# Turning the first layer's perceptron round: weights stand in four column tiles and the pixels move

## The diff under test

The perceptron's first matrix now stands as weights, 64 rows by 32 columns, at four places: quarter q writes its hidden units to partitions 32q to 32q+31 of one bank, with 512 pixels moving. One bank holds one half of a band. ScalarE adds the bias and thresholds (`relu`) into SBUF; TensorE then takes 128 pixels at a time as weights and moves the second matrix, 4 columns wide, so that the sum over the hidden units is made in PSUM (`hidden_sums`). ScalarE adds the last bias and thresholds (`width`), and its `square` now holds the factor 20 and the 1. VectorE's and GpSimd's steps for the perceptron are gone, and two steps of VectorE's split of the widths come two units later.

```diff
-            def hidden(n, q):
+            def hidden(n, s):
+                if n:
                     pe.wait_ge(x_in[n], 16)
-                if n:
-                    pe.wait_ge(hmax_done, m if n > 1 else m - 1)
+                if n > 1:
+                    pe.wait_ge(relu_done, 2 * n + s)
+                for q in range(NQ):
+                    if n == 0:
+                        pe.wait_ge(x0_in[q], 16)
+                    mm = pe.matmul(hidden_bank(n, s)[HID * q:HID * q + HID, :], w1_sb[C * s:C * s + C, :],
+                                   band_input(n)[C * s:C * s + C, 512 * q:512 * q + 512], start=True, stop=True)
+                mm.then_inc(h_ready, 1)
+
+            def hidden_sums(n, s):
+
+                pe.wait_ge(relu_done, 2 * n + s + 1)
+                if n and s == 0:
+                    pe.wait_ge(stack_done[0], n)
                 for t in range(NT):
-                    c0 = 512 * q + 128 * t
-                    mm = pe.matmul(hidden_bank(n, q)[:, 64 * t:64 * t + 64], band_input(n)[:, c0:c0 + 128], w1_sb,
+                    mm = pe.matmul(ksum_ps[:, 2 * t + s:NV:2 * NT], h_sb[:, 128 * t:128 * t + 128], w2_sb,
                                    start=True, stop=True)
-                mm.then_inc(h_ready, 1)
+                mm.then_inc(ksum_ready, 1)
...
                     spread_r(n, q)
-                    for g in (2 * m, 2 * m + 1):
-                        if hidden_at(g):
-                            hidden(*hidden_at(g))
+                    if n + 2 < NBAND:
+                        if 1 <= q <= 2:
+                            hidden_sums(n + 2, q - 1)
+                        if q < 2:
+                            hidden(n + 2, q)
...
+            def relu(n, s):
+
+                act.wait_ge(h_ready, 2 * n + s + 1)
+                if n + s:
+                    act.wait_ge(ksum_ready, 2 * n + s)
+                act.activation(h_sb, hidden_bank(n, s), ACT.Relu, bias=b1_c).then_inc(relu_done, 1)
+
+            def width(n):
+
+                act.wait_ge(ksum_ready, 2 * n + 2)
+                if n:
+                    act.wait_ge(ksq_done, n)
+                act.activation(kb, ksum_ps, ACT.Relu, bias=b2_c).then_inc(k1_done, 1)
+
             def square(n):
 
-                act.wait_ge(k2_done, n + 1)
-                act.activation(ka, kb, ACT.Square, scale=float(4.5 ** -0.5)).then_inc(ksq_done, 1)
+                act.wait_ge(k1_done, n + 1)
+                if n:
+                    act.wait_ge(a_ready, n)
+                act.activation(ka, kb, ACT.Square, bias=rate_c, scale=20.0 * RATE).then_inc(ksq_done, 1)
...
             def band_steps(n):
                 for u in range(UB):
                     g = UB * n + u
-                    if u == 7 and n + 2 < NBAND:
-                        square(n + 2)
                     if g + 2 < UNITS:
                         weights(g + 2)
                     if u % 2 == 0 and g:
                         keep_r(g // 2 - 1)
+                    if u in (2, 4) and n + 2 < NBAND:
+                        relu(n + 2, u // 2 - 1)
+                    if u == 6 and n + 2 < NBAND:
+                        width(n + 2)
+                    if u == 7 and n + 2 < NBAND:
+                        square(n + 2)
...
-            def hidden_max(n, q):
-
-                m = NQ * n + q
-                dve.wait_ge(h_ready, m + 1)
-                if m >= 2:
-                    dve.wait_ge(ksum_done, m - 1)
-                dve.tensor_tensor(hm[:, m % 2].rearrange("p (t o) -> p t o", t=NT),
-                                  hidden_bank(n, q)[:, 0:256].rearrange("p (t o) -> p t o", t=NT),
-                                  nb1_sb.unsqueeze(1).to_broadcast([128, NT, 2 * HID]), ALU.max).then_inc(hmax_done, 1)
-
-            def hidden_sum(n, q):
-
-                m = NQ * n + q
-                dve.wait_ge(hw_done, m + 1)
-                dve.tensor_reduce(ksum[:, 2 * NT * q:2 * NT * q + 2 * NT],
-                                  hm[:, m % 2].rearrange("p (v o) -> p v o", o=HID), AX_X, ALU.add)\
-                   .then_inc(ksum_done, 1)
-
-            def width(n):
-
-                dve.wait_ge(ksum_done, NQ * n + NQ)
-                dve.tensor_scalar(kb, ksum, b2k_c, 0.0, ALU.add, ALU.max).then_inc(k1_done, 1)
-                yield
-                dve.wait_ge(k1_done, n + 1)
-                dve.tensor_scalar(kb, kb, 20.0, 1.0, ALU.mult, ALU.add).then_inc(k2_done, 1)
-                yield
...
-            def hidden_weigh(n, q):
-
-                m = NQ * n + q
-                pool.wait_ge(hmax_done, m + 1)
-                h = hm[:, m % 2].rearrange("p (t o) -> p t o", t=NT)
-                pool.tensor_tensor(h, h, w2_sb.unsqueeze(1).to_broadcast([128, NT, 2 * HID]), ALU.mult)\
-                    .then_inc(hw_done, 1)
```

More of the change, by code:

```diff
@@ L49 @@
 NP = (NV - VA) // VP
-FIRST_HIDDEN = {0: 8, 1: 9, 2: 10, 3: 11, 4: 12, 6: 13}
 SUM_SLOTS = 6
@@ L77 @@
 SLOPE = 0.1
+RATE = float(4.5 ** -0.5)
 STD_SPATIAL = 1.4142135623730951 / 3
@@ L92 @@
 L0_COLS, L0_N = _columns(("graw", 256), ("g81", TAPS0))
-MLP_COLS, MLP_N = _columns(("w1", 2 * HID), ("w2", 2 * HID), ("b1", 2 * HID), ("b2", 1))
+MLP_COLS, MLP_N = _columns(("w1", HID), ("w2", NQ), ("b1", 1), ("b2", 1))
 L1_COLS, L1_N = _columns(("ws", FP), ("bconv", 1), ("mb1", MID), ("mb2", TAPS), ("std", TAPS), ("mlp1", MID),
@@ L127, in build @@
         cols = sb("cols", [128, 96])
-        w1_sb, w2_sb, nb1_sb, b2_c = (mlpc[:, MLP_COLS[n]] for n in ("w1", "w2", "b1", "b2"))
+        w1_sb, w2_sb, b1_c, b2_c = (mlpc[:, MLP_COLS[n]] for n in ("w1", "w2", "b1", "b2"))
         g81_neg = l0c[:, L0_COLS["g81"]]
@@ L148, in build @@
         cf, cc = columns(16, TAPS), columns(25, TAPS)
-        wmean, bmean, b2k_c = columns(34, 2), cols[0:1, 36:44], columns(44, 1)
-        w2b1, h12 = columns(45, HID), columns(77, MID)
-        eps_c, scratch_c, bs_c = columns(89, 1), columns(90, 1), columns(91, 1)
+        wmean, bmean = columns(34, 2), cols[0:1, 36:44]
+        h12 = columns(77, MID)
+        eps_c, scratch_c, bs_c, rate_c = (columns(89 + j, 1) for j in range(4))
         work = sb("work", [128, 16000])
@@ L169, in build @@
         blurred = carve(2 * 512).rearrange("p (n f) -> p n f", n=2)
-        hm = carve(2 * 256).rearrange("p (n f) -> p n f", n=2)
+        h_sb = carve(512)
         taps = carve(2 * VP * TAPS0).rearrange("p (n v w) -> p n v w", n=2, v=VP)
@@ L174, in build @@
         a_parts = carve(96).bitcast(BF16).rearrange("p (k g v) -> p k g v", k=2, g=GROUPS)
-        ksum, ka, kb, a_pix, s_pix, r_pix = (carve(NV) for _ in range(6))
+        ka, kb, a_pix, s_pix, r_pix = (carve(NV) for _ in range(5))
         res_pix = [carve(NV) for _ in range(2)]
@@ L192, in build @@
         banks = [psum[:, i, :] for i in range(8)]
-        h_ps, abc_ps, rs_ps, low_ps = banks[0], banks[2:5], banks[7], banks[5:7]
-        first_h_ps = [banks[0], banks[7], banks[5], banks[6]]
+        abc_ps, rs_ps, low_ps = banks[2:5], banks[7], banks[5:7]
+        first_h_ps = [[banks[0], banks[7]], [banks[5], banks[6]]]
+        ksum_ps = banks[1][:, 128:128 + NV]
         turned_a = [banks[1][:, 64 * k:64 * k + 64].bitcast(BF16)[0:AROWS] for k in range(2)]
@@ L209, in build @@
             sem(n) for n in ("mlp_in", "l0c_in", "bits_in", "l1c_in", "halo_in"))
-        nb1_done, g_done, setup_l1, borders, ones_done = (
-            sem(n) for n in ("nb1_done", "g_done", "setup_l1", "borders", "ones_done"))
+        g_done, setup_l1, borders, ones_done = (sem(n) for n in ("g_done", "setup_l1", "borders", "ones_done"))
         a_kept, arg_pool = sem("a_kept"), sem("arg_pool")
-        h_ready, hmax_done, hw_done, ksum_done = (sem(n) for n in ("h_ready", "hmax_done", "hw_done", "ksum_done"))
-        k1_done, k2_done, ksq_done, a_ready = (sem(n) for n in ("k1_done", "k2_done", "ksq_done", "a_ready"))
+        h_ready, relu_done, ksum_ready = (sem(n) for n in ("h_ready", "relu_done", "ksum_ready"))
+        k1_done, ksq_done, a_ready, rate_set = (sem(n) for n in ("k1_done", "ksq_done", "a_ready", "rate_set"))
         taparg_done, tapexp_done, s_ready, s_act, r_ready = (
@@ L258, in band_input, with hidden_bank @@
             return E[:, r0:r0 + BAND, :].rearrange("p r w -> p (r w)")[:, 0:XB]
-        def hidden_bank(n, q):
-            return h_ps if n > 1 else first_h_ps[q] if n == 0 else first_h_ps[q % 2]
+        def hidden_bank(n, s):
+            return first_h_ps[n][s] if n < 2 else banks[0]
         def on_pool(g):
@@ L278, in abc_read @@
             return (a_kept, pool_units(g) + 1) if on_pool(g) else argued(g)
-        def hidden_at(g):
-            m = FIRST_HIDDEN.get(g) if g < UB else 2 * NQ + 2 + g // 2 if g % 2 == 0 else None
-            return None if m is None or m >= NM else divmod(m, NQ)
         def tile_group(q):
@@ L381, in _ @@
         def _(pe):
-            def hidden(n, q):
-                m = NQ * n + q
-                if n == 0:
-                    pe.wait_ge(x0_in[q], 16)
```

(101 more changed lines are left out.)

## The program it belongs to

```python
h = relu(einsum('bchw,co->bohw', x, w1) + b1[None, :, None, None])        # 64 -> 32
ks = relu(einsum('bohw,o->bhw', h, w2[:, 0]) + b2[0]) * 20.0 + 1.0        # 32 -> 1
sigma = ks / 3.0
wgt = exp(-gauss_kernel / (2.0 * sigma[..., None, None] ** 2))            # 9x9 for each pixel
wgt = wgt / sum(wgt)
low_freq = sum over the 81 taps of shifted x * wgt
enhanced = x + low_freq
x = (enhanced - mean) / sqrt(var + 1e-05)
```

## Baseline

| | |
|---|---|
| time, median of 3 runs | 940.42 us (940.33 to 941.99) |
| profiled execution, span of the slowest core | 939.4 us |
| 198 to 244 us, 46 us of the first layer: TensorE matmuls busy | 38.1 us |
| VectorE busy | 41.3 us |
| ScalarE busy | 35.5 us |
| GpSimd busy | 36.8 us |
| granted TensorE clock there | 0.89 |

### Profiler output for the unedited kernel

How to read it: one execution, slowest core, us unless ns; L and a number is a source line. 1 busy time by engine, 2 the same in 40 slices (tenths; PEclk the granted TensorE clock), 3 DMA queues, 4 the chain that set the end, 5 groups by cost and what they waited for, 6 DMA issues and landing times.

```text
span 939.4 us, 18538 instructions; the slowest of 8 cores (928.2 to 939.4 us)
## 1 busy us (share of the span) xinstructions
PE 804.0 (86%) x7234; PEld 418.1 (45%) x7234; DVE 798.2 (85%) x1082; ACT 429.4 (46%) x873; POOL 728.0 (77%) x449
## 2 busy tenths in 40 slices
PE   4788888888888886647799999999999999999986
PEld 4676777777777775612222223222232222222322
DVE  3789898888888899769799989999998989999971
ACT  0657777777777778622332323232323323231210
POOL 2357777777777777627988898989898888989891
PEclk9787888888898898855699999999999999999999
DMA  8533333323333122044366766667675767667652
GB/s 203 173 92 92 93 92 92 92 92 93 92 92 93 48 59 59 14 101 90 59 120 126 145 138 132 138 141 149 134 152 122 155 128 142 143 140 149 131 113 68
DMA packets 46401, 105.40 MB, mean 112 GB/s; under 512 B 5757, under 2 KB 22654, under 8 KB 44394
## 3 DMA queue, kind: packets, MB, share of 16 engines
q1 hardware_dynamic: 36522, 69.87, 28.5%
q0 software_dynamic: 9504, 34.08, 20.2%
q10 hardware_dynamic: 288, 0.27, 0.1%
HBM read 36.31 MB, written 16.78 MB: 57 GB/s over the span
## 4 chain that ended last, share of the span: by engine, by line
PE 31%; DVE 22%; POOL 19%; DMA 13%; issue 10%; ACT 4%; SPq 0%; DVEq 0%; POOLq 0%; ACTq 0%
POOL work L1282 13%; DMA work<-work 12%; PE bank L532 11%; PE bank L449 6%; PE bank L516 5%; POOL work L1275 5%; PE bank L393 5%; DVE work L877 3%; DVE work L855 3%; DVE work L840 2%; DVE work L1029 2%; DVE work L886 2%; DVE work L814 2%; PE bank L414 2%; DMA image<-in_x 1%
## 5 line engine op out<-in xcount | busy, mean ns | idle before, releaser
L1029 DVE TENSOR_TENSOR work<-bank,image 128x1024 f32<-128x1024 f32 (+1 forms) x264 | 311.6, 1203 | 46.1 <-PE bank L516 32.1
L532 PE MATMUL bank<-image,l1c 64*64 64x512 f32 x2304 | 291.6, 609 | 6.2 <-DVE work L1043 6.0
L1282 POOL TENSOR_TENSOR work<-work 128x1024 f32<-128x1024 f32 (+1 forms) x99 | 258.9, 2615 | 5.0
L516 PE MATMUL bank<-work,sel_sf 108*128 108x512 bf16 x585 | 175.0, 403 | 25.1 <-ACT work L713 15.5
L1275 POOL TENSOR_TENSOR work<-work 128x1024 f32<-128x1024 f32 (+1 forms) x66 | 158.9, 2408 | 42.7 <-DMA work<-work 38.3
L449 PE MATMUL bank<-work 128*64 128x128 f32 (+1 forms) x2304 | 166.0, 298 | 24.6 <-ACT work L648 23.6
L648 ACT ACTIVATE work<-work 128x1024 f32<-128x1024 f32 x128 | 134.5, 1051 | 71.8 <-DVE work L877 70.3
L449 PEld LDWEIGHTS bank<-work 128*64 128x64 f32 x2304 | 139.3, 157 | 38.8 <-ACT work L648 29.0
L726 ACT ACTIVATE image<-work 128x1024 f32<-128x1024 f32 x31 | 32.8, 1059 | 244.8 <-POOL work L1282 244.8
L516 PEld LDWEIGHTS bank<-work,sel_sf 108*128 108x128 bf16 x585 | 41.6, 99 | 207.2 <-issue 63.6
L532 PEld LDWEIGHTS bank<-image,l1c 64*64 64x64 f32 x2304 | 70.8, 133 | 134.5 <-issue 117.5
(11 more groups left out here) (118 smaller groups left out, 890.7 us busy)
## 6 DMA issues: line engine op xcount, KB each, us to landing
work<-work POOLq DMA_DIRECT2D x64, 512.0 KB, 6.4
work<-image SPq DMA_DIRECT2D x128, 128.0 KB, 5.5
out<-work SPq DMA_DIRECT2D x64, 256.0 KB, 3.3
image<-in_x SPq DMA_DIRECT2D x14, 1024.0 KB, 5.8
work<-in_xt SPq DMA_DIRECT2D x51, 256.0 KB, 3.5
work<-in_xt SPq DMA_DIRECT2D x17, 288.0 KB, 4.0
image<-in_x SPq DMA_DIRECT2D x4, 256.0 KB, 6.9
work<-in_x SPq DMA_DIRECT2D x1, 1024.0 KB, 6.1
```

The lines of the kernel that those rows point to most:

```text
L516: mm = pe.matmul(spread_ps[u % 2][:, 512 * k:512 * k + 512], sel_sf_sb[:, t, :], sf_st[:, i % 2, 512 * k:512 * k + 512], start=True, stop= ...
L532: mm = pe.matmul(conv_ps[C * h:C * h + C, s, :], wconv_sb[C * s:C * s + C, t, :], E[C * s:C * s + C, r0:r0 + 2, dx:dx + W], start=(t == 0) ...
L1029: dve.tensor_tensor(dst.rearrange("p (r w) -> p r w", w=W), spread.rearrange("p (r w) -> p r w", w=W), E[:, r0:r0 + rows_of(i), dx:dx + W] ...
L1282: pool.tensor_tensor(a, a, prod[POOL_TAPS[k]][:, 0:n], ALU.add).then_inc(pool_done, 1)
```

## On the chip

Run time went up by 1.8%.

The changed kernel takes 956.51 us (median of 4 runs, 956.32 to 960.62) against 940.38 us for the kernel before in the same session: ratio 1.0181, 95% interval 1.0158 to 1.0203. It is 16 us slower. The profiled execution of its slowest core spans 958.8 us.

What follows compares the result with a forecast made beforehand. No engine was taken as full: VectorE's arguments end most waits, and ScalarE's queue limits the gain. 15 us from 14 bands plus 5 us at the start take 940.4 to 920 us, range 906 to 934.

Steps and rivals of the forecast that it cites:

- TensorE trades one set of matmuls for another with no loss: TensorE, each first-layer band: sixteen loads of 128 columns become eight wide and eight narrow matmuls, with no loss expected.
- whether ScalarE would find TensorE's products done: ScalarE, each band: about 1.4 us added, partly in idle time, since its evictions should find the new matmuls done.
- the rival: First layer: serial column tiles or ScalarE's in-order waits idle TensorE, lowering its clock; 0.8 us more per band, about 951 us; slower 0.08.
- VectorE's 3.3 us: VectorE, each band: four maxima and four sums removed, 3.3 us in all, which won't all come back.
- the bound of 1.8 us: Each band: removing perceptron work gains at most 1.8 us, as band 14 without it still takes 20.04 us.
- The period of 20.8 us: First layer: a band falls from 21.86 to 20.8 us, gaining 1.1 us in each of 14 bands, 15 us.
- The start's 5 us: Kernel start: sixteen matmuls leave the chain before the first widths, which no longer wait behind VectorE's queue; 5 us gained.

## Afterwards

### Why the prediction was wrong

The forecast was 920 us with a range of 906 to 934 and 0.88 for faster; the kernel took 956.5 us and got 16 us slower.

**The main cause.** TensorE's granted clock falls to its lower level, 1.2 GHz, for 10.2 us in a band of 24.2 us, where it stood there for 6.0 us in a band of 22.9 us in the kernel before (means of eleven bands). What brings this about is a wait that the change puts into TensorE's queue: the narrow sums may be written only once VectorE has copied the turned widths out of the same PSUM bank, and that copy stands behind an argument in VectorE's queue that itself waits for TensorE's blur. TensorE stands empty for 1.38 us, then does four narrow products of 4 columns in 1.03 us, and the clock falls to 0.50. The blur that follows takes 2.19 us where it takes 1.21 us at the full clock, the wide matmuls 1.70 to 1.93 us where 1.06 us would do. With the copy moved ahead of that argument, and nothing else, the kernel took 917.1 us. With the wait left and TensorE's two waits filled with matmuls that nobody uses, it took 914.2 us at a granted clock of 0.99. The mean period of a band went from 24.17 us to 21.27 and 21.16 us. The kernel before, its one long wait filled in the same way, went from 22.92 to 21.79 us. So the clock costs 3.0 us of a band in the changed kernel and 1.1 us in the one before; against these 1.9 us more, the change itself gains 0.6 us of a band.

**The step that failed** was the sentence that TensorE trades one set of matmuls for another with no loss. It weighed the matmuls' work and not what they wait for. As to the work it was right: at the full clock the perceptron's matmuls take 4.2 us of a band, and took 4.4 us before. I asked only whether ScalarE would find TensorE's products done, never whether TensorE would find the bank free, though the guard stands in the diff. And the clock entered only the rival, as the result of another fault.

**VectorE's 3.3 us.** The forecast said that these 3.3 us, taken off VectorE in each band, wouldn't all come back, and that holds: with the clock held up in both kernels 0.6 us of a band came back. VectorE has more idle time now, busy 34.9 of 46 us against 41.3, and in one band it sits idle for 4.3 us before an argument. But the bound of 1.8 us was read from a band without perceptron work, 20.04 us long, as the pace of ScalarE's queue. TensorE's clock had a mean of 0.74 in that band, and the chain of waits runs through its slowed blur from 376.35 to 381.25 us. In the kernel before with its wait filled, which leaves this band's own instructions as they were, it took 18.80 us at 0.82. So the bound held the clock as well.

**The period of 20.8 us.** The forecast had a band fall from 21.86 to 20.8 us. The reference of 21.86 us was one short band; the mean of eleven was 22.92 us. Without the new wait the mean was 21.27 us, and the bands in which the clock never fell took 20.3 us, so the 20.8 us lie near by luck: their starting point was 1.1 us too low.

**The start's 5 us: near in size, but in another place.** The forecast put them at the head of the chain, before the first widths. On the median of the eight cores band 2's reciprocals are copied at 86.2 us against 90.0 us before, 3.9 us earlier. Band 0's come no earlier, at 37.5 us against 36.8 us, so the head of the chain that I named gave nothing. The gain lies between the copies of band 0 and band 1, 24.9 us against 28.7 us, where the old kernel did six quarters of perceptron work and not four. From band 2 to band 15 the changed kernel's slowest core then needs 311.1 us where the old one's needed 293.5 us.

**The rival for slower** gave 951 us and named the lower clock. It had TensorE idle because the column tiles run one after another, or because ScalarE holds its exponentials back while it waits at a threshold. Neither is what happened. Two column tiles take as long as four (1.92 and 1.93 us). ScalarE does wait at the threshold, 16.6 us in twelve waits from 60 to 340 us, but TensorE waited for its exponentials for 0.6 us there, against 15.4 us before, and cutting the threshold from 512 to 32 columns left the kernel at 960.5 us. It came near the amount by luck.

The Trainium skill, "TensorE: Matmul & The Clock Gate", section "HAM oscillation — how this bites in real kernels", describes a kernel in which a wait of 3 to 5 us recurs and the clock drops behind it every time round. The trace agrees that a recurring wait is paid for again in the clock behind it (0.50 in this kernel, a mean of 0.99 with the waits filled), but here the waits were 1.4 us long.

**Open** is why a wait of 1.4 us is followed by the low clock in one band and not in another. With the copy moved, the wait for the reciprocals is still 1.41 us in every band, and four of the eleven bands have a mean clock of 1.00, the others 0.82 to 0.92. In the changed kernel itself one band of the eleven, from 306.18 to 327.71 us, has the new wait (1.37 us) and the narrow sums (1.03 us) and no fall behind them: the wide matmuls there take 1.06 us, and the band 21.53 us. So the wait and the sums together aren't always enough. Whether the narrow sums help the fall along wasn't tried by itself.

### What to carry to other kernels

When a change moves work to TensorE, ask of each new group what it waits for, and look at where the releasing instruction stands in its own engine's queue, above all when a shared PSUM bank is the reason. A short recurring wait can cost more than its length, through the clock of what follows: compare the same instruction's duration over a band, and read the granted clock window by window. Filling the wait with matmuls that nobody uses is a cheap test that tells clock from order; here it also gave the lowest time of the study, 914.2 us, though the 917.1 us of the moved copy lie within the spread of the runs.

### What the runs showed of the hardware

Adding 6 matmuls of 512 bf16 columns ahead of each of two waits, 1.47 us each, made a kernel 42 us faster, by a clock of 0.99 in place of 0.78. The fall needs no long gap: waits of 1.4 us stood before it, and the same waits also passed without one. Four column tiles of 32 columns, each with its own 512 moving columns in fp32, take 1.06 us together at the full clock and 1.93 us at the lower one, and two of them take 1.92 us there. Four matmuls of only 4 moving columns, with 128x128 fp32 weights, take 1.03 to 1.06 us, as long as those four wide ones at the full clock. Four with the same shape of weights and 64 moving columns took 1.10 us in the kernel before. So the number of moving columns hardly counts there. The weight loads were busy for 0.98 of 1.00 us of the narrow sums; that they set the time is my reading and wasn't tried.
